# A sort spread over a recurrent pipeline: another quota of sort steps per iteration, two norms in one slot, and unread products in the last iterations

### What is the reference?

```python
h = conv16(x)                                    # (16, 750, 64) -> (16, 735, 64), 16 taps
def attn(x):                                     # two layers of a recurrence over 735 steps
    x = x @ in_W.T + in_b
    for l in range(2):
        bx, dx = x @ B_W[l].T + B_b[l], x @ D_W[l].T + D_b[l]
        hs = scan(lambda h, b: tanh(h @ A_W[l].T + b), 0, bx)
        x = layernorm(x + hs @ C_W[l].T + C_b[l] + dx, ln_w[l], ln_b[l])
    return x @ out_W.T + out_b
h = h + attn(layernorm(h))
def ffn(x):                                      # graph attention over 262144 random edges as router
    e = leaky_relu(a_src[src] + a_dst[dst], 0.2) # plus one loop per node
    alpha = segment_softmax(e, dst)
    scores = layernorm(segment_sum(h_gat[src] * alpha, dst) + b_gat).mean(heads)
    return top2_gated_experts(x, scores)         # 4 experts, gelu
h = h + ffn(layernorm(h))
```

### What does the change do?

The quota after filling gives slot 14 a sort step, so that there are 13 per iteration instead of 12. For the first three iterations a `FILLING_QUOTA` of six steps holds; the earlier rule, one sort step in every slot of the first eight iterations, is gone. Norms 2 and 3 are both made in slot 13 (3 was in slot 14). `fill` ends at slot 8 instead of slot 9, and in slots 9 to 15 `idle_tap` issues one product into the convolution's bank, read by nobody, where a recurrent layer still steps and no other product stands in the slot; that is so in iterations after the last chunk's taps.

```diff
-        QUOTA = [1, 1, 1, 1, 1, 1, 1, 0, 0, 1, 1, 1, 1, 0, 0, 1]
+        QUOTA = [1, 1, 1, 1, 1, 1, 1, 0, 0, 1, 1, 1, 1, 0, 1, 1]
+        FILLING_QUOTA = [0, 1, 1, 0, 0, 1, 0, 0, 0, 0, 1, 0, 1, 0, 0, 1]
...
-                    quota = QUOTA if sorted_in is None else SEARCH_QUOTA
+                    quota = FILLING_QUOTA if at < 3 * STEPS else QUOTA if sorted_in is None else SEARCH_QUOTA
                     if kind in "vl":
-                        room = 3 * quota[at % STEPS] if at >= 8 * STEPS else 3
+                        room = 3 * quota[at % STEPS]
...
-                    if j in (8, 9, 13, 14):
-                        normed({8: 1, 9: 0, 13: 2, 14: 3}[j], i)
+                    for k in {8: (1,), 9: (0,), 13: (2, 3)}.get(j, ()):
+                        normed(k, i)
...
+            def idle_tap(i):
+
+                pe.wait_ge(s_seed, 2 * (i + 3) - 1)
+                mm(bank[2][:, 0:W], mean128[:, :], zeros[:, :], start=True, stop=True)
+
...
-                    if steps and j < 10:
+                    if steps and j < 9:
                         fill((not more) + (3 if j == 8 and (i < 9 or i % 8 == 0 or i > SORTED_IN and i % 2) else 0), i)
+                    if steps and j > 8 and not more:
+                        idle_tap(i)
```

### Where does the old version spend its time?

The page is one execution under the profiler, slowest core; times in us unless marked ns, Lnnn a source line. Parts: engine busy times, 40 slices in busy tenths (PEclk is TensorE's granted clock), DMA queues, the critical chain, the costliest instruction groups (busy, mean ns, idle before and its releaser), DMA issues.

```text
span 2813.9 us, 31574 instructions
## 1 busy us (share of the span) xinstructions
PE 1800.2 (64%) x8122; PEld 1334.3 (47%) x8122; DVE 1484.6 (53%) x4244; ACT 818.4 (29%) x2506; POOL 1835.4 (65%) x1821
## 2 busy tenths in 40 slices
PE   1589999999999999947777777776777000000000
PEld 1467777777777777624545445454545000000000
DVE  7997777777656554343333333333333333333487
ACT  0124555555444443313233332323333000000000
POOL 1775545555375567357777777777777777777783
PEclk9688999999999996755555555555555555555555
DMA  5090000000100000011111111111111111111421
GB/s 141 41 396 1 2 2 2 3 2 2 36 14 11 11 15 3 3 19 31 30 34 31 33 31 34 31 31 34 31 33 31 23 20 19 19 18 19 155 71 24
DMA packets 123359, 104.52 MB, mean 37 GB/s; under 512 B 72868, under 2 KB 111871, under 8 KB 118015
## 3 DMA queue, kind: packets, MB, share of 16 engines
q1 hardware_dynamic: 69919, 72.80, 8.0%
q0 software_dynamic: 46288, 16.47, 6.0%
q10 hardware_dynamic: 7056, 14.02, 1.4%
HBM read 41.52 MB, written 61.57 MB: 37 GB/s over the span
## 4 chain that ended last, share of the span: by engine, by line
PE 34%; POOL 30%; issue 15%; DVE 14%; DMA 5%; ACT 1%; POOLq 0%; DVEq 0%; ACTq 0%; SPq 0%
POOL gathered L691 23%; PE bank L1630 10%; PE bank L1717 6%; DMA gathered<-node_rows,ix_st 5%; POOL ends L701 4%; PE bank L1703 4%; PE bank L1684 3%; DVE keys_a L899 3%; DVE keys_b L899 3%; POOL gathered L687 3%; PE bank L1623 2%; PE bank L1662 2%; PE bank L1582 1%; PE bank L1671 1%; PE bank L1643 1%
## 5 line engine op out<-in xcount | busy, mean ns | idle before, releaser
L691 POOL DMA_INDIRECT gathered<-node_rows,ix_st x938 | 903.0, 963 | 300.2 <-issue 283.4
L736 ACT ACTIVATE ring<-bank,cols 128x16 f32<-128x16 f32 x1472 | 366.7, 274 | 552.2 <-PE bank L1630 523.5
L1630 PEld LDWEIGHTS bank<-ring,params 128*128 128x128 f32 x2940 | 449.5, 201 | 112.9 <-ACT ring L736 62.2
L1359 DVE TENSOR_TENSOR sc_e<-gathered,fil 128x32 f32<-128x32 f32 x134 | 28.8, 215 | 787.6 <-DMA gathered<-node_rows,ix_st 787.6
L1630 PE MATMUL bank<-ring,params 128*128 128x16 f32 x2940 | 429.4, 257 | 2.6 <-ACT ring L736 2.2
L1805 PE MATMUL bank<-XT,params 128*128 x368 | 217.4, 694 | 153.3 <-ACT area L811 153.3
L1819 PE MATMUL bank<-ident,lane_mg 128*128 128x128 f32 x8 | 2.1, 441 | 428.9 <-DVE lane_mg L1402 428.9
L657 POOL DMA_INDIRECT area<-keys,line x184 | 185.8, 1010 | 136.8 <-DVE line L1006 82.8
L1810 PE MATMUL bank<-params,area 128*128 128x64 f32 x736 | 253.2, 448 | 29.5 <-ACT area L811 29.5
L623 POOL TENSOR_TENSOR ring<-ring 128x256 f32<-128x256 f32 x87 | 86.5, 994 | 278.6 <-DVE ring L1270 274.1
L1717 PE MATMUL bank<-XT,wr 128*128 128x256 f32 x736 | 245.5, 432 | 33.0 <-DVE ring L1268 28.3
(11 more groups left out here) (384 smaller groups left out, 3339.3 us busy)
## 6 DMA issues: line engine op xcount, KB each, us to landing
states<-lane_src SPq DMA_DIRECT2D x24, 1024.0 KB, 25.4
gathered<-node_rows,ix_st POOLq DMA_INDIRECT x1072
states<-dump SPq DMA_DIRECT2D x136, 96.0 KB, 1.9
experts_out<-area ACTq DMA_DIRECT2D x47, 256.0 KB
XT<-experts_out SPq DMA_DIRECT2D x3, 2944.0 KB, 10.2
starts<-lane_src SPq DMA_DIRECT2D x4, 1024.0 KB, 7.1
area<-keys,line POOLq DMA_INDIRECT x184, 2.3
area<-experts_out SPq DMA_DIRECT2D x1, 2944.0 KB, 23.9
```

What stands on the lines that cost most here:

```text
L691: pool.indirect_dma_start(G[:, k, u, :], None, table, bass.IndirectOffsetOnAxis(ap=ix_st[:, k, u:u + 1], axis=0))\
L736: act.activation(hs[l][:, c % 3, j * B:(j + 1) * B], bank[STEP_BANK[l][c % 2]][:, j * B:(j + 1) * B], ACT.Tanh, bias=cols[:, B_B + l:B_B + ...
L1630: mm(bank[STEP_BANK[l][c % 2]][:, j * B:(j + 1) * B], aw[:, l, :], before_, start=False, stop=True, skip_group_check=True)\
```

### How fast was the old version?

| what | value |
|---|---|
| median of three runs (lowest to highest) | 2808.74 us (2801.10 to 2810.82) |
| the profiled execution's own time, its span | 2815.61 us, 2813.9 us |
| busy: PE, DVE, ACT, POOL | 1800.2, 1484.6, 818.4, 1835.4 us |
| DVE busy in 70 to 140 us, 140 to 210 us | 68.92, 68.90 us of 70 |
| POOL, roots of one iteration in the sort's time | 613.39 to 627.69 us |
| last block of starts on POOL, first gather of the scan | 1228.56 us, 1231.54 us |

### What happened to the run time?

The edit saved 1.8% of the run time.

The changed kernel takes 2759.22 us (median of four runs, 2755.99 to 2760.80) against 2809.78 us (2801.10 to 2814.71): a ratio of 0.982, 95% interval 0.9803 to 0.9837, or 50.6 us less. Executions of one kernel differ by about 1% and the longer ones mostly show a lower granted clock, so a profile is read beside its own execution's time: 2815.61 us before, 2760.52 us for the changed kernel. Between these two profiles the span falls by 55.1 us, to 2758.8 us.

What follows compares the result with a forecast made beforehand. VectorE's sort was taken to bound the pipeline while it fills, later the recurrence on TensorE and ScalarE. The terms 31 + 13 - 8 + 9 = 45 us saved gave 2764 us, range 2740 to 2792.

Steps and rivals of the forecast that it cites:

- The filling: First eight iterations: three shrink from 24.3 to some 14 us, saving 31 us; the next five save 13 us.
- The clock: Pipeline's end, unread products in slots 13 and 14: at most 25 us of a 70 us window return, 9 us counted.
- The thirteenth sort step: Iterations after the filling: it nearly fills VectorE, charged 0.4 us in each of 20 iterations, 8 us.
- The starts: GpSimd's 92 starts before the scan: end near 1166 us back to back, still hidden by a pipeline ending near 1184.

### Why the total was predicted well, and where its terms were not

The main cause is that the scan over the edges begins 60.9 us earlier (1170.68 instead of 1231.54 us), because the pipeline ahead of it lost two slow stretches: the filling, where VectorE's sort set the pace, and the last iterations, where TensorE's granted clock had fallen from 1.00 to 0.50. With the unread products alone the kernel before went from 2812.95 to 2772.29 us. The changed kernel without the products, that is with the new sort plan and norms alone, took 2775.23 us beside 2815.9 us. Each half is worth about 40 us by itself, and together they gave 50.6 us, since GpSimd's scatter of the starts then became the last thing ahead of the scan.

The filling: right up to iteration 5, and 7 us more behind it. The prediction said that three iterations fall from 24.3 us to about 14 us, held by GpSimd's chain of root steps, for 31 us, and the next five by 13 us in all. Measured at the first guess of the roots, which VectorE makes once per iteration, iteration 0 came 32.9 us earlier and iteration 5 another 13.4 us. Iteration 5 itself, just behind the filling, then went from 28.1 to 21.1 us, which the prediction did not have: the lead was 53.3 us in iteration 6, where 44 were counted. That belongs to the filling, as iteration 5 took 28 to 29 us in all three kernels with the filling of before, and 21 to 22 us in all four with the new one. The guess waited for GpSimd's last root step in iteration -1 (4.77 us) and in iteration 0 (0.69 us). The chain took 13.5 us in iteration -2 and 16.9 us in iteration -1, so these iterations lasted 14.4 and 17.8 us and not 14 each. With the filling of before put back into the changed kernel, the scan began 28.5 us later, and the median was 2797.07 us.

The clock: the mechanism right, the size wrong by almost four times. The prediction allowed 25 us of a 70 us window at most and counted 9 us, holding one or two products in slots 13 and 14 to be few beside eight missing taps. In the trace the five iterations from 43 to 48 went from 119.8 to 86.0 us, 33.8 us, above the stated maximum of 25 us too. In the run of the products alone the whole window from 1050 to 1120 us stood at a granted clock of 1.00, against 0.64 before, with 24 records of products more in the whole execution, and the pipeline's last rows came 40.2 us earlier. So the products in slots 13 and 14 were indeed few, and still enough there. In the recurrence every slot waits for the slot ahead of it, so a lower clock lengthens each step: in the kernel before, each record of a step's product took 263 ns and its weight load 192 ns from 990 to 1060 us, at a clock of 1.00, and 374 and 333 ns from 1075 to 1115 us, at 0.50 (medians). The Trainium skill says on its page "TensorE: Matmul & The Clock Gate", in the section "Part 1: The HAM clock gate", that the throttled state is the default and activity releases it, between 1.2 and 2.4 GHz. The traces agree: the granted clock is 0.50 or 1.00 in every 10 us window of this stretch in which it does not change, and with the unread products it stayed at 1.00.

The thirteenth sort step: cost right in kind and too small, worth left out. The prediction charged 8 us of the pipeline; with twelve steps instead of thirteen iteration 43 came 13.1 us earlier, so about that is its cost. But with twelve the sort ended two iterations later by the plan, the starts ended 38.4 us later in the profiled execution, and the kernel took 2793.40 instead of 2759.22 us. Part of that may be the clock, which fell in two iterations of that execution; the shortest execution, 2785.96 us, was still slower than any of the changed kernel. The step is paid in a place where there was time to spare and buys time on the chain that sets the end. The prediction priced it only where it costs.

The starts: time right, conclusion wrong. The prediction had them end near 1166 us and the pipeline near 1184 us, so that the starts stayed hidden. They ended at 1169 us, but the last rows were there by 1140 us, and so the starts were the limit, for about 26 us. Scattering only half of them shows it: the scan began at 1144.81 us and the kernel took 2737.95 us.

So it was in good part luck that the sum of 45 us came so near 50.6 us. The pipeline ended 86 us earlier, 41 us more than the sum. Of these 25 us are the clock's term, 9 us the filling's, and 5 us came behind iteration 48. The last 2 us are those by which the lead fell less from iteration 6 to 43 than the 8 us that were charged for the thirteenth step: by 5.6 us, to 47.7 us. Against that the starts, a floor that the sum did not have, let only 61 of the 86 us reach the scan's begin. Of the 61 us 55.1 us were left at the end of the profiled executions, and 50.6 us between the medians.

The norms: by the code, the third part does nothing by itself, though no run took it alone. In the changed plan slot 13 has no sort or search step, so the order of VectorE's instructions, and of every other engine's, is the same whether norm 3 is made in slot 13 or at the head of slot 14.

What stays open: from the scan's first gather to that of its last half round it took 1373.4 us in the changed kernel and 1368.4 us before. It was 1366.4 us with the products alone and 1372 to 1374 us in the other kernels with a new sort plan. These 5 us go against the change, and their cause is not known.

### What carries over to other kernels?

When two chains meet in one wait, work out the end of both after the change and take the later: a gain on one counts only down to the end of the other, and a step that slows the first may still be right if it hastens the second. In a pipeline with a recurrence, look at the granted clock of its last iterations, where the other work runs out; here unread products in two empty slots of six iterations were worth 40 us in the kernel before. Judge a sum term by term in the trace even where the total fits, since two misses can cancel.

### What did the runs show of the hardware that was not expected?

Unread products in two empty slots of six iterations brought the granted clock from 0.64 to 1.00 over a whole 70 us window in the kernel before. The trace's busy time hardly tells the two apart ahead of the fall: from 1060 to 1070 us TensorE was counted busy for 9.86 us with 58 products, and the clock fell at the end; with the unread products it was 10.00 us with 60, and the clock stayed.

The same products did not hold the clock in every kernel. In the changed kernel with twelve sort steps per iteration instead of thirteen it fell in spite of them, as these windows of 10 us show (start and end us; busy us and instructions of PE, its weight loads, DVE, ACT and POOL; granted clock; DMA share; GB/s):

```profile
1030.00:1040.00 10.00, 10.00 (x34) 7.98 (x33) 5.28 (x13) 3.05 (x11) 7.67 (x8) 0.50 0.07 13
1040.00:1050.00 10.00, 10.00 (x42) 6.92 (x42) 2.32 (x6) 3.56 (x12) 0.00 (x0) 0.50 0.01 3
1050.00:1060.00 10.00, 10.00 (x60) 8.62 (x58) 2.69 (x9) 3.50 (x14) 1.90 (x3) 0.79 0.04 6
```

Two of its iterations took 28 and 24 us there. In the changed kernel with the filling of before, ten executions of the same program had mean granted clocks from 0.692 down to 0.682 and took from 2788.25 to 2814.36 us, longer the lower the clock. So these products held the clock in some kernels and not in another, and what decides it is open.
